# A second staging place for the k and q packs, and row transposes later in the step

**Profiler page.** The page is one execution under the profiler, slowest core; times in us unless marked ns, Lnnn a source line. Parts: engine busy times, 40 slices in busy tenths (PEclk is TensorE's granted clock), DMA queues, the critical chain, the costliest instruction groups (busy, mean ns, idle before and its releaser), DMA issues.

```text
span 2242.1 us, 50110 instructions
## 1 busy us (share of the span) xinstructions
PE 2053.3 (92%) x18723; PEld 1539.8 (69%) x18723; DVE 1785.5 (80%) x4332; ACT 1439.7 (64%) x2933; POOL 309.2 (14%) x659
## 2 busy tenths in 40 slices
PE   6999998789999999999999999999999999999986
PEld 5778886567666767666666666666666766676654
DVE  5888886477979797979797979797979797979785
ACT  3545443367777777767676777767676776777663
POOL 0000000110202020202020202020202020202011
PEclk9999999789999999999999999999999999999988
DMA  6443433687777778687878787878777768677770
GB/s 237 158 164 136 149 132 106 113 139 137 128 138 126 141 125 147 118 151 114 151 115 150 115 145 120 141 124 147 118 140 124 146 121 151 114 151 124 123 114 20
DMA packets 149038, 297.67 MB, mean 133 GB/s; under 512 B 14514, under 2 KB 14546, under 8 KB 148690
## 3 DMA queue, kind: packets, MB, share of 16 engines
q1 hardware_dynamic: 137490, 256.97, 62.1%
q0 software_dynamic: 11328, 37.76, 6.1%
HBM read 110.12 MB, written 50.33 MB: 72 GB/s over the span
## 4 chain that ended last, share of the span: by engine, by line
PE 38%; DVE 21%; issue 19%; DMA 11%; ACT 10%; SPq 2%; POOL 0%; DVEq 0%; ACTq 0%; POOLq 0%
PE bank L597 12%; DMA kp<-stage_k 9%; DVE prob L1133 8%; PE t_pair L643 7%; PE bank L624 7%; PE bank L609 6%; ACT prob L841 5%; DVE probT L1148 2%; ACT probT L741 2%; DVE st_ln L1091 2%; PE bank L517 2%; DVE z L1098 1%; PE t_pair L534 1%; SPq L368 1%; DVE neg_max L1143 1%
## 5 line engine op out<-in xcount | busy, mean ns | idle before, releaser
L841 ACT ACTIVATE prob<-prob,neg_max 128x512 f32<-128x512 f32 x1024 | 731.6, 716 | 336.5 <-DVE neg_max L1143 331.0
L1133 DVE CUSTOM_DVE_ANT_0 prob<-bank,adj_sb 128x512 f32<-128x512 f32 x1024 | 664.8, 686 | 185.4 <-PE bank L609 182.2
L609 PE MATMUL bank<-kp,qp 128*128 128x512 f32 x1024 | 410.2, 443 | 23.5 <-DVE row_max L1133 21.2
L643 PEld LDWEIGHTS t_pair<-ident,prob 64*128 64x128 f32 x8192 | 284.3, 143 | 160.8 <-issue 66.6
L643 PE MATMUL t_pair<-ident,prob 64*128 64x64 f32 x8192 | 320.2, 230 | 59.4 <-ACT recip L741 51.1
L1148 DVE COPY probT<-t_pair 128x1024 f32<-128x1024 f32 x256 | 311.8, 1218 | 5.0 <-PE t_pair L643 5.0
L741 ACT ACTIVATE probT<-t_pair 128x1024 f32<-128x1024 f32 x256 | 259.1, 1012 | 36.6 <-PE t_pair L643 34.3
L624 PE MATMUL bank<-probT,v 128*32 128x256 f32 x4096 | 252.5, 388 | 1.3 <-DVE probT L1148 1.3
L609 PEld LDWEIGHTS bank<-kp,qp 128*128 128x128 f32 x1024 | 178.6, 193 | 77.9 <-DVE row_max L1133 39.9
L597 PE MATMUL bank<-woT,oT 128*128 128x512 f32 x756 | 215.7, 411 | 2.7 <-DVE oT L912 2.3
L597 PE MATMUL bank<-xT,wkT 128*128 128x512 f32 x768 | 209.8, 396 | 1.5 <-DVE xT L912 1.5
(11 more groups left out here) (125 smaller groups left out, 2162.7 us busy)
## 6 DMA issues: line engine op xcount, KB each, us to landing
kp<-stage_k SPq DMA_DIRECT2D x256, 256.0 KB, 7.2
qp<-stage_q SPq DMA_DIRECT2D x256, 256.0 KB, 11.1
x_raw<-in_x_dram SPq DMA_DIRECT2D x16, 1024.0 KB, 7.2
adj_raw<-in_adj_t_dram SPq DMA_DIRECT2D x16, 1024.0 KB, 9.4
outT_spill<-outT SPq DMA_DIRECT2D x16, 1024.0 KB, 5.1
v<-outT_spill SPq DMA_DIRECT2D x16, 1024.0 KB, 12.3
z<-in_x_dram POOLq DMA_DIRECT2D x64, 256.0 KB, 3.5
adj_sb<-in_adj_dram SPq DMA_DIRECT2D x64, 256.0 KB, 12.7
```

Of the source, the lines that this page charges most:

```text
L609: mm(s_bank[j % 2][:, :], qp[:, g % 2, j, t * P:(t + 1) * P], kp[:, g % 2, j, :], start=True, stop=True).then_inc(s_ps, 1)
L643: ins = nc.tensor.transpose(t_pair[j // 2][:, half, c:c + HALF], prob[r, s % 2, j, mt * P:(mt + 1) * P], ident[r, r])
L841: nc.scalar.activation(prob[:, s % 2, j, :], prob[:, s % 2, j, :], ACT.Exp, scale=2.0, bias=neg_max[:, s % 2, j:j + 1], accum_out=row_sum[ ...
L1133: nc.vector.tensor_tensor_reduce(prob[:, s % 2, j, :], s_bank[j % 2][:, :], adj_sb[:, t, :], 1.0, LOWEST, ALU.add, ALU.max, row_max[:, g % ...
```

**Timings so far.**

- median of 3 runs: 2244.79 us (2240.87 to 2245.34)
- the profiled execution's own time: 2244.27 us
- its span: 2242.1 us
- mean granted TensorE clock: 0.968
- TensorE busy: 2053.3 us (92%)
- VectorE busy: 1785.5 us (80%)
- ScalarE busy: 1439.7 us (64%)
- share of the chain that ended last: transfers kp<-stage_k: 9%
- issue of one transfer to landing, median: kp<-stage_k, qp<-stage_q: 7.2 us, 11.1 us

**Reference program.**

```python
def gnn(x, adj):                       # layer 0, x is (16, 512, 512)
    top1 = argmax(x.mean(axis=1) @ router_w + router_b)       # one expert for each batch
    out = adj @ (x @ expert_w[top1])
    return relu(batch_norm(out))       # statistics over all batches of the same expert

def attention(x, adj):                 # layer 1, 16 heads of width 32
    q, k, v = split_heads(x @ Wq.T), split_heads(x @ Wk.T), split_heads(x @ Wv.T)
    a = q @ k.T * scale + 2 * adj
    o = softmax(a) @ v
    return merge_heads(o) @ Wo.T

x = layernorm(x + gnn(x, adj))
x = layernorm(x + attention(x, adj))
```

**Modification.** The staging tiles of k and q get a second place, chosen by the pack's number modulo 2, and the semaphore `packed` becomes one for each place: ScalarE waits for the transfers of the pack two before. The memory comes from the scratch for GpSimd's DMA descriptors, which is set to 8192. On TensorE the row transposes of y and x1 stand behind the third projection part instead of ahead of the third score, y ahead of x1; VectorE takes up y and x1 behind the third head's bias and maximum, y first. ScalarE's high split of x1 stands behind the second exponential. The split of o, both parts, moves behind the copies and exponentials for packs 0 to 2 and stays where it was at step 1. The relus of y move from steps 2, 3 and 4 to steps 3 and 4.

```diff
--- before.py
+++ after.py
@@ -46,7 +46,7 @@
 O_NORMED = {s + 1: i for s, i in O_STEPS.items()}
 X_LOADS = {2: 0, 4: 1, 5: 2, 6: 3}
 Y_STEPS = {5: 0, 6: 1, 7: 2, 8: 3}
-RELU_STEPS = {2: (0,), 3: (1, 2), 4: (3,)}
+RELU_STEPS = {3: (0, 1), 4: (2, 3)}
 Y_NORMED = {s + 1: i for s, i in Y_STEPS.items()}
 
 XT_STEPS = {s + 2: i for s, i in Y_STEPS.items()}
@@ -157,7 +157,7 @@
             probT = sb(l1, "probT", [P, J, NT, 2 * P])
             adj_sb = sb(l1, "adj_sb", [P, NT, N])
             z = sb(l1, "z", [P, NT + 1, H])
-            stage = {m: [sb(l1, f"stage_{m}{p}", [P, N], F32R) for p in range(2)] for m in "kq"}
+            stage = {m: [sb(l1, f"stage_{m}{p}", [P, 2, N], F32R) for p in range(2)] for m in "kq"}
             recip = sb(l1, "recip", [P, N])
             recip_wide = sb(l1, "recip_wide", [P, NT * J, HD])
             row_max = sb(l1, "row_max", [P, 2, NT * J])
@@ -226,7 +226,7 @@
         dense_ps = {m: sem(f"dense_ps_{m}") for m in "kqvo"}
         stage_hi = {m: sem(f"stage_hi_{m}") for m in "kq"}
         stage_lo = {m: sem(f"stage_lo_{m}") for m in "kq"}
-        packed = {m: sem(f"packed_{m}") for m in "kq"}
+        packed = {m: [sem(f"packed_{m}{ring}") for ring in range(2)] for m in "kq"}
         v_done = sem("v_done")
         s_ps = sem("s_ps")
         s_max = sem("s_max")
@@ -366,7 +366,7 @@
                     wait_apart(sp, split, NT * b + g + 1)
                     for part in ((half, half + 2) if m == "k" else (2 * half, 2 * half + 1)):
                         sp.dma_start(f32(dst[part * HD:(part + 1) * HD, ring, :, :]).rearrange("p j n -> p (j n)"),
-                                     f32(stage[m][half][:, :])).then_inc(packed[m], 16)
+                                     f32(stage[m][half][:, ring, :])).then_inc(packed[m][ring], 16)
 
             def spill_x1(b):
                 wait_apart(sp, x1_done, NT * b + NT)
@@ -603,7 +603,7 @@
                 g, t = s // NT, s % NT
                 if t == 0 and heads[0] == 0:
                     for m in "kq":
-                        pe.wait_ge(packed[m], 64 * (NT * b + g + 1))
+                        pe.wait_ge(packed[m][g % 2], 64 * ((NT * b + g) // 2 + 1))
                 for j in heads:
                     need(pe, s_max, 64 * b + J * s + j - 1)
                     mm(s_bank[j % 2][:, :], qp[:, g % 2, j, t * P:(t + 1) * P], kp[:, g % 2, j, :],
@@ -685,16 +685,16 @@
                         pe.wait_ge(s_max, 64 * B)
                         for t in (1, 2):
                             dense("o", b, t, range(NT - 1), last_o_bank[t])
-                    if (s in XT_STEPS or s in Y_STEPS) and not last:
-                        pe.wait_ge(pT_act, STEPS * b + s)
-                        if s in XT_STEPS:
-                            x1_transpose(b + 1, XT_STEPS[s], xT_bank)
-                        if s in Y_STEPS:
-                            y_rows(b + 1, Y_STEPS[s], y_bank, 1 - par)
                     if ahead:
                         scores(nb, ns, (2,))
                     if there:
                         dense(kind, b + rel, i, (2,), dense_bank)
+                    if (s in XT_STEPS or s in Y_STEPS) and not last:
+                        pe.wait_ge(pT_act, STEPS * b + s)
+                        if s in Y_STEPS:
+                            y_rows(b + 1, Y_STEPS[s], y_bank, 1 - par)
+                        if s in XT_STEPS:
+                            x1_transpose(b + 1, XT_STEPS[s], xT_bank)
                     if ahead:
                         scores(nb, ns, (3,))
                     if there:
@@ -829,8 +829,8 @@
                         act.wait_ge(y_ps, NT * b + NT)
                     copy(v[:, par, i, :], ps[:, :]).then_inc(v_done, 1)
                 else:
-                    need(act, packed[kind], 64 * (NT * b + i))
-                    copy(stage[kind][0][:, :], ps[:, :]).then_inc(stage_hi[kind], 1)
+                    need(act, packed[kind][i % 2], 64 * ((NT * b + i) // 2))
+                    copy(stage[kind][0][:, i % 2, :], ps[:, :]).then_inc(stage_hi[kind], 1)
 
             def exp(b, s, j):
                 g, t = s // NT, s % NT
@@ -873,18 +873,19 @@
                     ahead = not (last and ns == 0)
                     group_end = s % NT == 0 and not (first and s == 0)
                     gb, gg = (b, s // NT - 1) if s > 0 else (b - 1, G - 1)
-                    if s in OT_STEPS and not (first and s == 1):
-                        oT_high(b if s > 1 else b - 1, OT_STEPS[s])
+                    if s == 1 and not first:
+                        oT_high(b - 1, OT_STEPS[s])
                     if s > 0:
                         copy_probT(b, s - 1)
                     elif not first:
                         copy_probT(b - 1, STEPS - 1)
                     if ahead:
                         exp(nb, ns, 0)
+                        exp(nb, ns, 1)
                     if s in XT_STEPS and not last:
                         xT_high(b + 1, XT_STEPS[s], xT_bank)
-                    if ahead:
-                        exp(nb, ns, 1)
+                    if s in OT_STEPS and s > 1:
+                        oT_high(b, OT_STEPS[s])
                     kind, i, rel = SLOTS[s]
                     if kind != "o" and is_live(s, first, last):
                         dense_out(kind, i, dense_bank, b + rel, 1 - par)
@@ -1118,7 +1119,7 @@
 
             def stage_low(kind, i, ps, b):
                 dve.wait_ge(stage_hi[kind], NT * b + i + 1)
-                low(stage[kind][1][:, :], ps[:, :], stage[kind][0][:, :]).then_inc(stage_lo[kind], 1)
+                low(stage[kind][1][:, i % 2, :], ps[:, :], stage[kind][0][:, i % 2, :]).then_inc(stage_lo[kind], 1)
 
             def bias_and_max(b, s, heads):
 
@@ -1206,19 +1207,23 @@
                     if ahead:
                         bias_and_max(nb, ns, (0, 1))
                         negate_max(nb, ns, 0)
-                    if s in OT_STEPS and not (first and s == 1):
-                        oT_low(b if s > 1 else b - 1, OT_STEPS[s])
+                    if s == 1 and not first:
+                        oT_low(b - 1, OT_STEPS[s])
                     if s > 0:
                         copy_probT(b, s - 1)
                     elif not first:
                         copy_probT(b - 1, STEPS - 1)
+                    if ahead:
+                        bias_and_max(nb, ns, (2,))
+                    if s in Y_STEPS and not last:
+                        add_y(b + 1, Y_STEPS[s], y_bank)
                     if s in XT_STEPS and not last:
                         xT_low(b + 1, XT_STEPS[s], xT_bank)
-                    if s in Y_STEPS and not last:
-                        add_y(b + 1, Y_STEPS[s], y_bank)
                     if ahead:
-                        bias_and_max(nb, ns, (2, 3))
+                        bias_and_max(nb, ns, (3,))
                         negate_max(nb, ns, 1)
+                    if s in OT_STEPS and s > 1:
+                        oT_low(b, OT_STEPS[s])
                     if kind in "kq" and there:
                         stage_low(kind, i, dense_bank, b + rel)
                     if kind == "o" and there:
@@ -1264,7 +1269,7 @@
     from concourse import mybir as _mybir
     from concourse.bass_utils import run_bass_kernel_spmd as _run
 
-    nc = _bacc.Bacc("TRN2", target_bir_lowering=False, num_devices=1)
+    nc = _bacc.Bacc("TRN2", target_bir_lowering=False, num_devices=1, dynamic_dma_scratch_size=8192)
     given = {name: _np.asarray(inputs[name]) for name in _INS}
     given["adj_t"] = given["adj"].transpose(0, 2, 1)
     given["L0_gnn_router_w"] = given["L0_gnn_router_w"].T
```

**Effect.** Change in run time: -3.8%.

The kernel after takes 2157.1 us (median of four runs, 2155.03 to 2157.94), the kernel before 2242.83 us in the same comparison (2239.12 to 2245.34). The ratio is 0.9618, 95% interval 0.96 to 0.9635: 85.7 us less. The profiled execution has a span of 2155.7 us and a mean granted clock of 0.985 instead of 0.968.

A forecast was written before the change was run, and what follows sets the result against it. The prediction took TensorE as running almost without a pause except one stop per batch. From 2244.8 us it took 92 us for the wait and its clock and 12 us for later transposes and split of o: 2141 us, range 2115 to 2172.

The forecast's parts named there:

- The wait was on the path: At a batch's first step, ScalarE's k staging waits for pack 1's transfers, and TensorE stands behind the recip copy; 3.6 us counted.
- The clock behind the wait: In the 14 us holding and following the stop, the granted clock is 0.78 and 0.74; price 2.5 us per batch.
- 6.1 us a batch for the wait and its clock: Gain from the second staging place: 3.6 us of wait plus 2.5 us of clock at each of 15 batch borders, 92 us.
- the smaller scratch: Scratch for GpSimd's DMA descriptors: should cost nothing, like the shift of the relus.
- The row transposes: Placed later, they spare TensorE's probT wait, about 1.8 us per batch; counted 0.8 us, 12 us in all, split of o included.
- The split of o: Its later place shares the 0.8 us per batch, 12 us in all, counted with the later row transposes.
- The way to the other side: Wait moves to TensorE at step 3, and later transposes wait for VectorE 0.5 us in six steps: about 2260 us; slower 0.04.

**Why the prediction was right, and where its sum was off.**

**The main cause.** The kernel got 86 us faster, and 61 of them come from one wait taken away. Once per batch ScalarE had to write k of pack 2 to a staging tile that four transfers of k of pack 1 still read. With the staging places doubled and nothing else changed but the scratch the kernel took 2179.3 us against 2239.94 us; with only that of k doubled, 2178.6 us. Most of the rest, 19 us when done alone (2220.91 us), comes from the new order, in which the row transposes of y and x1 stand behind the third projection part. The two add up to 80 us; the 6 us that are missing to 86 are within the intervals.

**The wait was on the path.** The forecast read it from two rows and from ScalarE's order: ScalarE idle 5.12 us ahead of the k staging, the recip copy right behind it, TensorE idle 3.83 us until that copy was done. This was right. ScalarE is busy only 64% of the time and looks harmless in the shares; it is its order that carries the wait to TensorE. All 15 waits of this kind took 51.1 us of TensorE before, in the page's row of the transposes, 3.4 us each.

**The clock behind the wait.** The forecast added about 2.5 us for the lower clock after the stop. In the batch that it looked at this was right: TensorE's busy time in steps 0 and 1 was 8.16 + 6.90 us before and 7.30 + 5.06 us after, 2.7 us more. Short windows of the kernel before show how it goes (start and end, length; busy PE, PEld, DVE, ACT, POOL with their instructions; granted clock; DMA share; GB/s).

```profile
1333.00:1335.00 2.00, 1.83 (x32) 0.83 (x32) 0.37 (x3) 0.00 (x0) 0.00 (x0) 1.00 1.05 186
1335.00:1337.00 2.00, 0.00 (x0) 0.00 (x0) 0.00 (x0) 0.00 (x0) 0.00 (x0) 1.00 1.08 146
1337.00:1339.00 2.00, 0.34 (x6) 0.34 (x8) 0.84 (x2) 1.47 (x3) 0.00 (x0) 0.72 1.13 141
1339.00:1341.00 2.00, 2.00 (x33) 1.88 (x30) 0.45 (x1) 1.85 (x6) 0.00 (x0) 0.50 1.06 134
1341.00:1343.00 2.00, 2.00 (x6) 1.52 (x6) 1.43 (x6) 0.70 (x1) 0.00 (x0) 0.50 1.06 135
1343.00:1345.00 2.00, 2.00 (x7) 1.57 (x6) 1.97 (x4) 1.52 (x4) 0.00 (x0) 0.58 1.05 265
1345.00:1347.00 2.00, 2.00 (x27) 1.48 (x27) 1.71 (x6) 0.31 (x1) 0.00 (x0) 1.00 0.59 215
```

TensorE stands from 1334.8 to 1338.7. Towards the end of this the granted clock falls from 1.00 (2.4 GHz) to 0.50 (1.2 GHz), and it stays there through the next six microseconds of full work. The Trainium skill, "TensorE: Matmul & The Clock Gate", Part 1, says that a gate passes either all or half of the pulses, by how busy the engine has been of late. The trace agrees with the two levels, 1.00 and 0.50; the values between them are stretches that hold both.

**The step that was mis-sized: 6.1 us a batch for the wait and its clock.** Measured were 4.4 us in the mean of twelve batches, 61 us in all for this part instead of 92. Three things make the difference. First, the forecast took the clock's price from one batch, and that was one of the dear ones: TensorE's busy time in steps 0 and 1 fell by 2.7 us there and by 1.8 us in the mean. Step 1, the one behind the stop, ranges from 5.1 to 6.9 us over the batches before; its mean is 6.34 us. In two of the twelve no clock was lost. One of them is this (steps 0, 1 and 2), where the stop was only 1.4 us:

```profile
1779.04:1787.86 8.82, 7.40 (x89) 5.43 (x85) 5.95 (x16) 6.01 (x14) 1.05 (x1) 1.00 1.08 166
1787.86:1792.97 5.11, 5.05 (x52) 4.00 (x49) 4.40 (x11) 3.16 (x8) 0.00 (x0) 1.00 1.08 179
1792.97:1800.51 7.54, 7.39 (x84) 4.77 (x80) 7.30 (x21) 5.66 (x14) 1.47 (x4) 1.00 0.69 179
```

Second, VectorE takes a part back at step 2. The same rows show it: when step 1 runs in 5.1 us, step 2 takes 7.5 us, with VectorE busy 7.3 of them in 21 instructions. Behind a slow step 1 of 6.9 us it took 6.9 us, and VectorE, which had done 14 instructions in step 1 instead of 11, was busy 6.6 us in 17. So VectorE had used the slow step to get ahead; that this alone makes step 2 shorter is argued from these rows, not shown by a run. In the mean step 2 is 0.5 us longer after the change (7.03 to 7.55 us). The forecast had no term for it. Third, in three of the twelve batches after the change step 0 is 8.7 to 9.2 us instead of 7.3: TensorE stops for some 1.4 us in the middle of the transposes, with nothing in the profile that it waits for. The row of one of them (start, us, instruction, idle time before it):

```profile
1190.04 0.34 PE L643 MATMUL t_pair<-ident,prob 64*128 64x64 f32 x5 [1.42 <-issue]
```

That is 0.4 us a batch. The same stops come at the same three batches with the split of o left as before (step 0 of 9.2, 9.0 and 8.7 us), and at two of the three with the second places alone (9.3 and 8.7 us). With only the place of k doubled, and a scratch of 12288 instead of 8192, no step 0 was longer than 7.9 us. So the second place of q or the smaller scratch, which the forecast put at nothing, may bring them; neither was tried without the other. In the times of the runs this is too small to show (2178.6 us beside 2179.3 us, with runs that spread over 5 to 7 us). What the stops are stays open.

The three come to 0.7, 0.5 and 0.4 us a batch. With the wait itself, which the forecast took as 3.6 us and which was 3.5 us in the mean of these twelve batches, they make up the difference between 6.1 and 4.4. The run times give 61 us, 4 us a batch, with an interval from 3.9 to 4.4 us. The total came nearer than this term, since the other one was off the other way: 12 us were forecast for the new order and 19 us measured.

**The row transposes: 0.8 us a batch were forecast, 1.2 us measured.** The forecast held back because VectorE is full in these steps. The wait of 1.8 us a batch for ScalarE's probT copy did go, and steps 6, 9 and 10 gained 0.3, 0.3 and 0.6 us without the later split of o (the kernel with the split left as before), step 7 lost 0.1. So about two thirds of the removed wait came back as time. The third that did not is at step 8. There TensorE had waited 0.7 us of the 2 us for that copy; now it waits 1.7 us for VectorE's maximum instead, in each of the twelve batches. The row of one of them:

```profile
1345.33 0.50 PE L609 MATMUL bank<-kp,qp 128*128 128x512 f32 x1 [1.65 <-DVE row_max L1134]
```

VectorE is busy 10.1 of the 10.4 us of this step without the later split of o. So the reason for which the forecast held back was right, at this one step.

**The split of o: counted with the above as a small gain, it brings nothing in the traces.** At step 8 it now stands behind the last maxima on VectorE, and ScalarE's recip copy, which overwrites what the split reads, waits 1.39 us for it; TensorE then waits 0.55 us ahead of its transposes. The timeline of the kernel after, one batch:

```profile
1349.74 0.69 DVE L913 TENSOR_TENSOR oT<-recip,oT 128x512 fp32r<-128x512 f32 x1
...
1350.52 0.60 ACT L741 ACTIVATE recip<-t_pair 128x512 f32<-128x512 f32 x1 [1.39 <-DVE oT L913]
...
1351.17 1.21 PE L643 MATMUL t_pair<-ident,prob 64*128 64x64 f32 x32 [0.55 <-ACT recip L741]
```

Step 8 is 0.6 us longer for it, and steps 9 and 13 together are shorter by as much. The run times (2157.1 us with it, 2159.98 us without) don't exclude a gain of a few us.

**The way to the other side did not come.** The forecast's strongest way to a slower kernel was that the wait only moves to step 3, where the scores first need pack 1 of k and q. Step 3 takes 5.00 us before and after, and TensorE has no wait for these transfers in it. The forecast counted on 15 us from the start of step 0; it is 20 us in the kernel after (7.74 + 5.12 + 7.55 us), enough even with the transfer engines full (DMA share 1.07 to 1.10 in these steps of one batch).

**What to carry to other kernels.**

Look for the wait that occurs once per iteration on an engine that is mostly idle, and follow that engine's order to what stands behind it; the share of busy time hides it. A second place for the buffer that a transfer reads is worth the wait plus what the slow clock costs afterwards, but only for the buffer whose writer waits: here k, not q. Size such a term from all iterations, since one batch gave 5.8 us where the mean was 4.4, and ask which engine is next to fill up, because it takes a part back one step later.

**What was not expected of the hardware.**

The clock's answer differed from batch to batch for nearly the same stop. In the kernel before the step behind the stop took anything from 5.1 to 6.9 us, with the clock of that step between 1.00 and 0.70. Two neighbouring batches of it show this best (steps 0 and 1 of each): TensorE stood 2.89 us in the first and 2.78 us in the second, and only the second lost clock.

```profile
770.05:780.33 10.28, 7.39 (x88) 5.43 (x84) 5.96 (x16) 6.02 (x14) 1.05 (x1) 1.00 1.08 156
780.33:785.45 5.12, 5.07 (x53) 4.01 (x49) 4.41 (x11) 3.17 (x8) 0.00 (x0) 1.00 1.06 197
...
880.35:890.48 10.13, 7.35 (x89) 5.44 (x85) 5.93 (x16) 6.00 (x14) 1.05 (x1) 1.00 1.08 153
890.48:897.07 6.59, 6.59 (x51) 5.13 (x48) 5.49 (x14) 3.95 (x11) 0.00 (x0) 0.74 1.07 212
```

Even a stop of 1.65 us, one of those that stay open, was once followed by a low clock, in the kernel with the second places alone:

```profile
868.30:877.61 9.31, 7.66 (x88) 5.60 (x85) 5.93 (x16) 6.84 (x16) 1.05 (x1) 0.99 1.08 158
877.61:884.08 6.47, 6.47 (x50) 5.07 (x49) 5.40 (x14) 3.32 (x8) 0.00 (x0) 0.76 1.09 202
```

while the same batch of the kernel after had the same stop (step 0 of 9.23 us) and a step 1 of 5.11 us at 1.00. With the new order alone one batch had the same step 0 (11.95 us) as before (11.99 us), but a step 1 of 5.56 us at a clock of 0.89, where before it was 6.90 us at 0.70:

```profile
1315.95:1327.90 11.95, 8.13 (x89) 6.14 (x85) 5.96 (x16) 6.75 (x16) 1.05 (x1) 0.91 1.10 150
1327.90:1333.46 5.56, 5.56 (x50) 4.43 (x48) 4.52 (x13) 2.54 (x5) 0.00 (x0) 0.89 1.02 223
```

So the price of one stop has to be given as a mean over many.
